# Routed tiles of a two-layer block: ScalarE's copies ahead of silu, and base rows in two tables

## The chip, the cores and the metric

The kernel runs on one core of one Trainium2 chip. The metric is the device time of one execution in microseconds. A core has TensorE (PE in the profile; PEld is its weight load), VectorE (DVE), ScalarE (ACT), GpSimd (POOL) and SyncE (SP). They run side by side and meet only at semaphores. SP and POOL issue the DMAs here.

## What is computed

Two layers of gated cross-attention, each followed by a mixture of experts, on 1,024 tokens (16 x 64) of 256 columns. The change lies in the last part, the experts of layer 1. Each token takes its two best of eight experts. All experts share a base weight, and each adds a product of rank 64 to it:

```python
base_g = x @ base_gate            # 256 -> 896
base_u = x @ base_up
for e in range(8):
    g = base_g + x @ gate_A[e] @ gate_B[e] * 0.25
    u = base_u + x @ up_A[e] @ up_B[e] * 0.25
    h = silu(g) * u
    oe = h @ base_down + h @ down_A[e] @ down_B[e] * 0.25
    out = out + we[..., None] * oe   # we: the routing weight, 0 if e isn't one of the token's two
x = x + tanh(g_ffn[1]) * out
```

## The kernel before

Each engine has one program, written out by hand in its own block; the order of the lines is the order of its work. `Banks` and `Stage` count how often each of the eight PSUM banks was filled and emptied, and `wait_full`, `wait_emptied` and `claim` wait on those counts.

**The dense stage.** For each of the eight token tiles of 128 rows TensorE computes the base products g and u, each in a half of 512 columns (G0) and a half of 384 (G1): `g0`, `u0`, `g1`, `u1`. ScalarE copies them from PSUM into `gu_rows` (`dense_out`, L1028), and SP stores a whole tile, 896 KB, to the table `base_rows` in HBM (L651) once all four are copied. `gu_rows` has two slots in the space called `proj`.

**The routed stage.** The 2,048 pairs of token and expert are sorted by expert into `TILES1` = 23 tiles of 128 rows, one expert to a tile. POOL gathers a tile's token rows (`gather_x`, L782, 1 KB a row) and its base rows (`gather_base`, L786, 7 KB a row) by indirect DMA into two slots each, multiplies silu(g) by u in two halves (`hidden1`, L797), and adds the finished rows to `sum_rows` in HBM by an accumulating indirect DMA (`add_result`, L790). Its loop is unrolled, and its order is

```python
            for t in range(TILES1):
                if t + 2 < TILES1:
                    base_used(t)
                    gather_base(t + 2)
                if t + 3 < TILES1:
                    rows_turned(t + 1)
                    gather_x(t + 3)
                if t + 1 < TILES1:
                    hidden1(t + 1, 0)
                    hidden1(t + 1, 1)
                if t > 0:
                    add_result(t - 1)
```

`base_used(t)` waits until VectorE has added all four base parts of tile t. `rows_turned` waits for TensorE's transposes of a tile's rows.

TensorE, VectorE and ScalarE work in steps (`step1` of each); ten passes of a hardware loop hold two steps each, with steps ahead of it and behind it. In step t, TensorE does the first-half gate and up products of tile t+1 (L1528, L1529), transposes the hidden rows of tile t (L1154 on `early`; 4 blocks to bank 4, 3 to bank 5), transposes the rows of tile t+2 (L1154 on `rings`), does the second-half products of t+1, the products of rows t+2 with A (L1161), the down products of tile t (L1537; 12, then transposes, then 9), and the last product of tile t-1 (L1551, L1552). Matmuls of this stage work on a value split in two parts: ScalarE rounds a bank to the high part (`hidT_hi`, `xaT_hi`), VectorE subtracts it for the low part (`hidT_lo`, `xaT_lo`).

VectorE's step: add the base rows to the first half of tile t+1 (`add_base1`, L2037), the low part of the hidden rows (`hidT_lo`, L2069) with the second half's base add between its two halves, `haT_lo`, `xaT_lo`, the low part of the expert's down factor (`factor_low`, L2045, which begins with a load of the tile's expert number into a register), and the result row (`result1`, L2059).

ScalarE's step: a result row of tile t-1 (`inner_rows`), silu of the first half of tile t+1 (`silu1`, L1074), the copy of the first four hidden blocks (hT0, L850), the copy of the next rows (`next_rows`, L850 on `small_rings`), the copy of the last three hidden blocks (hT1), the copy behind the A products (`next_xa`, L1064), silu of the second half, the down factor's high part (`factor_high`, L1091, with a load of the expert number), and two small copies.

In the trace's names `early` holds silu(g) and the hidden rows, `rings` the gathered token rows, `small_rings` the turned rows and the A products.

Of the kernel before, what the change touches and what calls it, by code (L numbers as in the profile page):

```python
# [7 lines left out]
F32 = mybir.dt.float32  # L8
# [7 lines left out]
P = 128  # L16
# [88 lines left out]
def flamingo_two_layers(nc, x, ctx_tokens, g_xattn, g_ffn, l0x, l0f, l1x, l1f, out):  # L105
# [30 lines left out]
    token_rows = nc.dram_tensor("token_rows", (T, D), F32, kind="Internal").ap()  # L136
    base_rows = nc.dram_tensor("base_rows", (T, 2 * F1), F32, kind="Internal").ap()
    sum_rows = nc.dram_tensor("sum_rows", (T + P, D), F32, kind="Internal").ap()

    with ExitStack() as stack:  # L140
# [3 lines left out]
        def sem(name):  # L144
            return stack.enter_context(nc.semaphore(name))
# [274 lines left out]
        xn1_stored, base_stored = sem("xn1_stored"), [sem(f"base_stored{s}") for s in range(2)]  # L420
        gu_loaded = [sem(f"gu_loaded{s}") for s in range(2)]
        x1_loaded = [sem(f"x1_loaded{s}") for s in range(2)]
# [86 lines left out]
        def in_ffn1(name, t, lead):  # L509
# [9 lines left out]
            return ffn1_tail, f"{name}_{at - 2 * LOOPS1 + lead}", 0  # L519


        inputT0 = [xnT, qT, *(r.rearrange("p a d -> p (a d)").rearrange("p (k t) -> p k t", k=KD) for r in (o_tok, y_tok))]
# [9 lines left out]
        def _(sp):  # L532
# [114 lines left out]
            for t in range(NT):  # L647
                for half in range(2):
                    for name in ("g", "u"):
                        dense1.wait_emptied(sp, f"{name}{half}_{t}")  # L650
                sp.dma_start(base_rows[bass.ts(t, P), :],  # L651
                             gu_rows[:, t % 2, :, :].rearrange("p a f -> p (a f)")).then_inc(base_stored[t % 2], 16)

# [9 lines left out]
        def _(pool):  # L663
# [115 lines left out]

            gu_flat = gu_rows.rearrange("p s a f -> p s (a f)")  # L780

            def gather_x(t):  # L782
                pool.indirect_dma_start(xrow[:, t % 2, :], None, token_rows,  # L783
                                        bass.IndirectOffsetOnAxis(ap=gather_ids[:, t:t + 1], axis=0)).then_inc(x1_loaded[t % 2], 16)

            def gather_base(t):  # L786
                pool.indirect_dma_start(gu_flat[:, t % 2, :], None, base_rows,
                                        bass.IndirectOffsetOnAxis(ap=gather_ids[:, t:t + 1], axis=0)).then_inc(gu_loaded[t % 2], 16)

# [14 lines left out]

            def base_used(t):
                for half in range(2):
                    for n in ("g", "u"):
                        stage, name, i = in_ffn1(f"{n}{half}", t, 1)
                        stage.wait_emptied(pool, name, i)

# [9 lines left out]
            for s in range(2):  # L820
                pool.wait_ge(base_stored[s], 16 * (NT // 2))
            gather_base(0)
            gather_base(1)
            pool.wait_ge(y_added, 16 * 2)
# [4 lines left out]
            rows_turned(0)  # L829
            gather_x(2)  # L830
            hidden1(0, 0)
            hidden1(0, 1)
            for t in range(TILES1):
                if t + 2 < TILES1:
                    base_used(t)
                    gather_base(t + 2)
                if t + 3 < TILES1:
                    rows_turned(t + 1)
                    gather_x(t + 3)
                if t + 1 < TILES1:  # L840
# [7 lines left out]
        def _(act):  # L848
# [179 lines left out]
            def dense_out(t):  # L1028
                if t >= 2:
                    act.wait_ge(base_stored[t % 2], 16 * (t // 2))  # L1030
                for half, (lo, hi) in enumerate(((0, G0), (G0, F1))):
                    for a, name in enumerate(("g", "u")):
                        dense1.wait_full(act, f"{name}{half}_{t}")
                        if (half, name) == (1, "u") and t + 2 < NT:
                            dense_hi(t + 2)
                        dense1.empty(copy(gu_rows[:, t % 2, a, lo:hi], psum[4 * (t % 2) + 2 * half + a][:, 0:hi - lo]),
                                     f"{name}{half}_{t}")
# [52 lines left out]

            def factor_high(g, t):  # L1091

                e = act.value_load(tile_expert[0:1, bass.ds(t + TILES0, 1)], min_val=0, max_val=E - 1)
                at = (g % 2) * (R + D)
                copy(down_hi[:, :, at:at + R], wdA1[:, bass.ds(e * (FB1 * R), FB1 * R)].rearrange("p (f r) -> p f r", f=FB1)
                     ).then_inc(wdA_hi_ready, 1)

            def step1(stage, i, r, t, G=True, N=True, done=True):

                g, d, n, f = r + 1, r, r + 2, r - 1  # L1100
                if done:
                    inner_rows(stage, i, f, t - 1)
                if G:
                    silu1(stage, i, 0, g)
                stage.wait_full(act, f"hT0_{d}", i)
                copy(hidT_hi[:, 0:4, :], psum[4][:, 0:4 * P].rearrange("p (f t) -> p f t", f=4)).then_inc(hT_hi_ready, 1)
                if N:
                    next_rows(stage, i, n)
                stage.wait_full(act, f"hT1_{d}", i)
                copy(hidT_hi[:, 4:FB1, :], psum[5][:, 0:(FB1 - 4) * P].rearrange("p (f t) -> p f t", f=FB1 - 4)  # L1110
                     ).then_inc(hT_hi_ready, 1)
                if N:
                    next_xa(stage, i, n)
                if G:
                    silu1(stage, i, 1, g)
                if done:
                    if G:
                        factor_high(g, t + 1)
                    next_haT(stage, i, f)
                if N:  # L1120
                    next_xaT(stage, i, n)
# [7 lines left out]
            act.wait_ge(parts_ready, PARTS)  # L1129
            factor_high(0, 0)  # L1130
# [4 lines left out]
            factor_high(1, 1)  # L1135
            act.wait_ge(weights_ready, 1)
# [494 lines left out]
        def _(dve):  # L1631
# [400 lines left out]
            def add_base1(stage, i, half, g, landed):  # L2032
                lo, hi = (0, G0) if half == 0 else (G0, F1)
                dve.wait_ge(gu_loaded[g % 2], landed)
                for a, (name, dst) in enumerate((("g", act_g), ("u", hid))):
                    stage.wait_full(dve, f"{name}{half}_{g}", i)
                    stage.empty(tt(dst[:, g % 2, lo:hi], psum[2 * half + a][:, 0:hi - lo], gu_rows[:, g % 2, a, lo:hi], ALU.add),  # L2037
                                f"{name}{half}_{g}")
# [5 lines left out]

            def factor_low(g, t):  # L2045

                e = dve.value_load(tile_expert[0:1, bass.ds(t + TILES0, 1)], min_val=0, max_val=E - 1)
# [14 lines left out]
            def step1(stage, i, r, t, landed, G=True, N=True, done=True):  # L2062

                g, d, n, f = r + 1, r, r + 2, r - 1
                if G:
                    add_base1(stage, i, 0, g, landed)
                for half, (lo, hi) in enumerate(((0, 4), (4, FB1))):
                    dve.wait_ge(hT_hi_ready, t * 2 + (half + 1))
                    stage.empty(tt(hidT_lo[:, lo:hi, :], psum[4 + half][:, 0:(hi - lo) * P].rearrange("p (f t) -> p f t", f=hi - lo),  # L2069
                                   hidT_hi[:, lo:hi, :].bitcast(F32), ALU.subtract), f"hT{half}_{d}")  # L2070
                    if half == 0 and G:
                        add_base1(stage, i, 1, g, landed)
                if done:
                    inner_low(stage, i, f, t - 1)
                if N:
                    next_xaT(stage, i, n, t + 3)
                if done:
                    if G:
                        factor_low(g, t + 1)
                    result1(stage, i, f, t - 1)  # L2080
# [3 lines left out]
            dve.wait_ge(y_added, 16 * 2)  # L2084
            factor_low(0, 0)
# [3 lines left out]
            factor_low(1, 1)  # L2089
            step1(ffn1_first, 0, 0, 0, 16, done=False)  # L2090
# [37 lines left out]
```

## Time and profile before

| | before |
|---|---|
| median of three runs | 596.66 us (591.54 to 596.99) |
| profiled execution | 594.93 us, its span 592.9 us |
| PE busy | 456.4 us, 77% of the span |
| DVE busy | 317.1 us, 53% |
| ACT busy | 252.5 us, 43% |
| POOL busy | 193.9 us, 33% |
| mean granted TensorE clock | 0.892 |

The span runs from the first to the last instruction; the device time has some 2 us around it. Busy shares are means over stages with different limits. The routed stage takes about the last 200 us. Register, semaphore and branch instructions aren't counted as busy, and "issue" is idle time for which the profile shows no wait. TensorE's matmuls are pipelined, so their modelled durations overlap.

### The profile page before, as it was taken

The numbers are of one execution on the slowest core, as the hardware profiler recorded it, in microseconds if no ns is written. First come the engines' busy times: TensorE is split into PE (matmuls) and PEld (weight loads), VectorE is DVE, ScalarE is ACT, GpSimd is POOL, SyncE is SP. The second block draws the span as 40 slices with busy tenths as digits, with TensorE's granted clock in tenths as the row PEclk, the third lists the DMA queues.
The fourth block names the chain that finished last, engine by engine and source line by source line (L and its number), as shares of the span: only waits on it lengthen the run. The fifth ranks groups of instructions, "written<-read, shape, count | busy, mean of one in ns | idle before, by whom it ended". The sixth has DMA issues, their size and how long they took to land.

```text
span 592.9 us, 9431 instructions
## 1 busy us (share of the span) xinstructions
PE 456.4 (77%) x2639; PEld 354.9 (60%) x2640; DVE 317.1 (53%) x711; ACT 252.5 (43%) x554; POOL 193.9 (33%) x193
## 2 busy tenths in 40 slices
PE   2598977657987887077885699859999899999980
PEld 2455744545544443065663688749778788888870
DVE  5876677455211223446664348335666666666650
ACT  2646845223322223023440246635555555555540
POOL 4000000012930000534000200165777777777732
PEclk9978999567998999578997589958999999999995
DMA  7990000023795221289800424554555555565423
GB/s 219 372 323 2 18 0 0 0 82 106 258 343 170 71 71 54 79 185 213 170 1 1 142 89 162 204 195 143 132 129 150 156 151 159 159 159 155 137 36 88
DMA packets 39525, 78.29 MB, mean 132 GB/s; under 512 B 4616, under 2 KB 31248, under 8 KB 39440
## 3 DMA queue, kind: packets, MB, share of 16 engines
q0 software_dynamic: 11840, 45.36, 28.3%
q1 hardware_dynamic: 27664, 32.67, 16.6%
q8 instruction: 11, 0.18, 0.1%
q14 instruction: 10, 0.08, 0.0%
HBM read 58.22 MB, written 20.84 MB: 133 GB/s over the span
## 4 chain that ended last, share of the span: by engine, by line
PE 39%; DMA 14%; issue 14%; DVE 12%; ACT 9%; POOL 8%; POOLq 0%; DVEq 0%; SPq 0%; ACTq 0%
PE bank L1161 14%; DMA proj<-base_rows,gather_ids 8%; PE bank L1154 7%; PE bank L1333 6%; ACT att L882 5%; POOL early L802 3%; DMA rings<-expert_inputs 3%; PE bank L1483 2%; POOL sum_rows L794 2%; PE bank L1485 2%; PE bank L1484 2%; DMA sum_rows<-yrow,add_ids 2%; PE bank L1537 2%; DMA x_and_xn<-in_x 1%; DVE wB_parts L1920 1%
## 5 line engine op out<-in xcount | busy, mean ns | idle before, releaser
L711 POOL TENSOR_TENSOR rstd<-var_eps,minus_half 128x8 f32<-128x8 f32 x4 | 6.6, 1661 | 172.2 <-DVE var_eps L1682 172.2
L1333 PE MATMUL bank<-region,small_rings 128*128 (+1 forms) x96 | 52.5, 633 | 6.8 <-issue 5.7
L2037 DVE TENSOR_TENSOR early<-bank,proj 128x512 f32<-128x512 f32 (+1 forms) x92 | 52.9, 617 | 6.0 <-DMA proj<-base_rows,gather_ids 3.9
L1154 PE MATMUL bank<-ident,rings 128*128 128x128 f32 x166 | 32.2, 301 | 30.4 <-issue 20.8
L1537 PE MATMUL bank<-base_down_hi,hidT_hi 128*128 128x320 f32 x161 | 53.5, 333 | 1.8 <-DVE hidT_lo L2069 1.8
L802 POOL TENSOR_TENSOR early<-early 128x512 f32<-128x512 f32 (+1 forms) x46 | 52.6, 1167 | 6.3 <-ACT early L1074 5.4
L794 POOL DMA_INDIRECT sum_rows<-yrow,add_ids x23 | 37.0, 1609 | 40.4 <-DVE yrow L2059 37.3
L1537 PE MATMUL bank<-base_down_hi,hidT_lo 128*128 128x320 f32 x161 | 49.8, 309 | 0.0
L1154 PEld LDWEIGHTS bank<-ident,early 128*128 128x128 f32 x241 | 30.5, 153 | 32.2 <-issue 23.1
L1537 PE MATMUL bank<-base_down_lo,hidT_hi 128*128 128x320 f32 x161 | 49.7, 309 | 0.0
L1154 PE MATMUL bank<-ident,early 128*128 128x128 f32 x241 | 39.3, 296 | 11.9 <-POOL tile_expert L671 9.1
L1154 PEld LDWEIGHTS bank<-ident,rings 128*128 128x128 f32 x166 | 21.1, 153 | 35.0 <-issue 26.4
L783 POOL DMA_INDIRECT rings<-token_rows,gather_ids x23 | 22.5, 977 | 55.2 <-DVE wB_parts L1920 48.6
L1074 ACT ACTIVATE early<-early 128x512 f32<-128x512 f32 (+1 forms) x46 | 26.4, 575 | 31.8 <-DVE early L2037 31.8
L1528 PE MATMUL bank<-wB_parts,xaT_hi 128*128 x92 | 38.5, 418 | 1.2 <-DVE xaT_lo L2042 1.2
L850 ACT ACTIVATE proj<-bank 128x512 f32<-128x512 f32 (+3 forms) x48 | 24.8, 533 | 34.4 <-PE bank L1154 22.4
L2069 DVE TENSOR_TENSOR hidT_lo<-bank,hidT_hi 128x512 fp32r<-128x512 f32 (+1 forms) x46 | 28.5, 620 | 13.6 <-ACT hidT_hi L850 13.6
L1529 PE MATMUL bank<-wB_parts,xaT_lo 128*128 x92 | 35.0, 380 | 0.0
L954 ACT ACTIVATE early<-bank 128x256 f32<-128x256 f32 x24 | 9.2, 384 | 59.0 <-PE bank L1333 59.0
L1537 PEld LDWEIGHTS bank<-base_down_hi,hidT_hi 128*128 128x128 f32 x161 | 30.3, 188 | 2.3 <-issue 2.3
L882 ACT ACTIVATE att<-bank,bk_heads,headmask 128x256 f32<-128x256 f32 x64 | 29.7, 622 | 3.9 <-PE bank L1161 3.9
L1161 PE MATMUL bank<-turned,proj 128*128 128x256 f32 x96 | 28.0, 451 | 4.2 <-ACT turned L850 4.1
(277 smaller groups left out, 1082.8 us busy)
## 6 DMA issues: line engine op xcount, KB each, us to landing
base_rows<-proj SPq DMA_DIRECT2D x8, 896.0 KB, 3.5
region<-in_L_ffn_gate_B POOLq DMA_DIRECT2D x2, 1792.0 KB, 16.3
region<-in_L_ffn_up_B POOLq DMA_DIRECT2D x2, 1792.0 KB, 33.3
rings<-expert_inputs SPq DMA_DIRECT2D x24, 128.0 KB, 2.1
expert_outputs<-yrow SPq DMA_DIRECT2D x24, 128.0 KB, 1.7
expert_inputs<-yrow SPq DMA_DIRECT2D x2, 1024.0 KB, 8.0
region<-in_L_ffn_gate_w SPq DMA_DIRECT2D x2, 1024.0 KB, 9.3
region<-in_L_ffn_up_w SPq DMA_DIRECT2D x2, 1024.0 KB, 10.1
```

The lines of the kernel that those rows point to most:

```text
L794: pool.indirect_dma_start(sum_rows, bass.IndirectOffsetOnAxis(ap=add_ids[:, t:t + 1], axis=0), yrow[:, t % 2, :], None, compute_op=ALU.add ...
L802: pool.tensor_tensor(hid[:, t % 2, lo:hi], act_g[:, t % 2, lo:hi], hid[:, t % 2, lo:hi], ALU.mult).then_inc(hid1_ready, 1)
L882: ins = act.activation(kT_heads[:, m, :, h, :], psum[5][:, bass.ts(m, 2 * P)].rearrange("p (b s) -> p b s", b=4), ACT.Identity, bias=bk_he ...
L1074: act.activation(act_g[:, g % 2, lo:hi], act_g[:, g % 2, lo:hi], ACT.Silu).then_inc(silu1_ready, 1)
L1154: ins = pe.transpose(out[0:blk.shape[1], at:at + rows], blk, idt[0:rows, 0:rows])
L1161: ins = pe.matmul(out, lhsT, rhs, start=(n == 0), stop=(n == len(pairs) - 1))
L1333: ins = pe.matmul(psum[bank][:, 0:2 * F0], xT[:, s, k, :], wgu0[:, bass.ds(e * (KD * 2 * F0) + k * 2 * F0, 2 * F0)], start=(k == 0), stop= ...
L1528: pe.matmul(out, xaT_hi[:, g % 2, a, :], wB1_r[:, cols], start=True, stop=False)
L1529: stage.filled(pe.matmul(out, xaT_lo[:, g % 2, a, :], wB1_r[:, cols], start=False, stop=True), f"{name}{half}_{g}")
L1537: ins = pe.matmul(psum[6][:, at:at + R + D], h[:, f, :], w[:, f, at:at + R + D], start=(f == 0 and w is down_hi and h is hidT_hi), stop=(f ...
L2037: stage.empty(tt(dst[:, g % 2, lo:hi], psum[2 * half + a][:, 0:hi - lo], gu_rows[:, g % 2, a, lo:hi], ALU.add), f"{name}{half}_{g}")
L2069: stage.empty(tt(hidT_lo[:, lo:hi, :], psum[4 + half][:, 0:(hi - lo) * P].rearrange("p (f t) -> p f t", f=hi - lo), hidT_hi[:, lo:hi, :].b ...
```

## The change

ScalarE's step does the hT0 copy, the next rows' copy and the hT1 copy first, and then the silu of the first half. The loads of the expert number leave `factor_high` and `factor_low`: ScalarE does its load ahead of the hT0 copy, VectorE between the first base add and `hidT_lo`.

`base_rows` becomes two tables, of 1,024 columns (g and u of the first half) and of 768. `gu_rows` keeps its two slots; each now holds g0, u0, g1, u1 one after another. SP stores each half when its own two copies are done, so 16 stores take the place of 8. POOL gathers each half with a DMA and a semaphore of its own, so 46 gathers take the place of 23. The second half's gather for tile t+2 stands where the whole gather stood. The first half's gather for tile t+3 stands behind the row gather, ahead of the multiplies; it waits for VectorE's first-half add of tile t+1. VectorE waits for each half's own gather.

```diff
-    base_rows = nc.dram_tensor("base_rows", (T, 2 * F1), F32, kind="Internal").ap()
+    base_rows = [nc.dram_tensor(f"base_rows{half}", (T, 2 * n), F32, kind="Internal").ap() for half, n in enumerate((G0, G1))]
...
+        def base_part(slot, half, a):
+
+            n, at = (G0, 0) if half == 0 else (F1 - G0, 2 * G0)
+            return gu_flat[:, slot, at + a * n:at + (a + 1) * n]
...
             for t in range(NT):
-                for half in range(2):
+                for half, at in ((0, slice(0, 2 * G0)), (1, slice(2 * G0, 2 * F1))):
                     for name in ("g", "u"):
                         dense1.wait_emptied(sp, f"{name}{half}_{t}")
-                sp.dma_start(base_rows[bass.ts(t, P), :],
-                             gu_rows[:, t % 2, :, :].rearrange("p a f -> p (a f)")).then_inc(base_stored[t % 2], 16)
+                    sp.dma_start(base_rows[half][bass.ts(t, P), :], gu_flat[:, t % 2, at]).then_inc(base_stored[t % 2], 16)
...
-            def gather_base(t):
-                pool.indirect_dma_start(gu_flat[:, t % 2, :], None, base_rows,
-                                        bass.IndirectOffsetOnAxis(ap=gather_ids[:, t:t + 1], axis=0)).then_inc(gu_loaded[t % 2], 16)
+            def gather_base(t, half):
+                at = slice(0, 2 * G0) if half == 0 else slice(2 * G0, 2 * F1)
+                pool.indirect_dma_start(gu_flat[:, t % 2, at], None, base_rows[half],
+                                        bass.IndirectOffsetOnAxis(ap=gather_ids[:, t:t + 1], axis=0)
+                                        ).then_inc(gu_loaded[t % 2][half], 16)
...
-            def base_used(t):
-                for half in range(2):
-                    for n in ("g", "u"):
-                        stage, name, i = in_ffn1(f"{n}{half}", t, 1)
-                        stage.wait_emptied(pool, name, i)
+            def base_used(t, half):
+                for n in ("g", "u"):
+                    stage, name, i = in_ffn1(f"{n}{half}", t, 1)
+                    stage.wait_emptied(pool, name, i)
...
             for s in range(2):
-                pool.wait_ge(base_stored[s], 16 * (NT // 2))
-            gather_base(0)
-            gather_base(1)
+                pool.wait_ge(base_stored[s], 32 * (NT // 2))
+            for t in range(2):
+                for half in range(2):
+                    gather_base(t, half)
...
             gather_x(2)
+            base_used(0, 0)
+            gather_base(2, 0)
             hidden1(0, 0)
             hidden1(0, 1)
             for t in range(TILES1):
                 if t + 2 < TILES1:
-                    base_used(t)
-                    gather_base(t + 2)
+                    base_used(t, 1)
+                    gather_base(t + 2, 1)
                 if t + 3 < TILES1:
                     rows_turned(t + 1)
                     gather_x(t + 3)
+                    base_used(t + 1, 0)
+                    gather_base(t + 3, 0)
...
 # ScalarE's step
-                if G:
-                    silu1(stage, i, 0, g)
+                if done and G:
+                    e_g = factor_expert(t + 1)
                 stage.wait_full(act, f"hT0_{d}", i)
                 copy(hidT_hi[:, 0:4, :], psum[4][:, 0:4 * P].rearrange("p (f t) -> p f t", f=4)).then_inc(hT_hi_ready, 1)
...
                      ).then_inc(hT_hi_ready, 1)
+                if G:
+                    silu1(stage, i, 0, g)
                 if N:
                     next_xa(stage, i, n)
...
 # VectorE's step
             def add_base1(stage, i, half, g, landed):
-                dve.wait_ge(gu_loaded[g % 2], landed)
+                dve.wait_ge(gu_loaded[g % 2][half], landed)
...
                 if G:
                     add_base1(stage, i, 0, g, landed)
+                if done and G:
+                    e_g = factor_expert(t + 1)
```

## Rows read from the trace of the kernel before

**Rows 1.** Table of stretches: stretch in us, busy us (x instructions), granted clock, DMA share, GB/s
```profile
core 0: us, PE busy (x) PEld busy (x) DVE busy (x) ACT busy (x) POOL busy (x), PEclk, DMA share, GB/s
500.00:558.00 58.00, 53.92 (x354) 47.71 (x353) 38.42 (x75) 32.20 (x81) 42.79 (x38) 1.00 0.55 157
```

**Rows 2.** Waits, 432 to 558: who waited for whom; total us, times, longest
```profile
POOL sum_rows L794 <- DVE yrow L2059: 24.1, 17, 1.9
...
PE bank L1161 <- ACT small_rings L850: 9.7, 15, 1.0
...
DVE early L2037 <- DMA proj<-base_rows,gather_ids: 3.6, 9, 0.7
```

**Rows 3.** Timeline of TensorE: start us, us, operation, [idle before <- releaser]
```profile
455.57 0.98 PE L1154 MATMUL bank<-ident,early 128*128 128x128 f32 x7
...
457.97 0.71 PE L1161 MATMUL bank<-att,small_rings 128*128 x4 [0.50 <-ACT small_rings L850]
...
463.07 0.96 PE L1154 MATMUL bank<-ident,early 128*128 128x128 f32 x7
```

**Rows 4.** Timeline of ScalarE, the same step
```profile
456.31 0.63 ACT L1074 ACTIVATE early<-early 128x512 f32<-128x512 f32 x1 [1.41 <-DVE early L2037]
456.85 0.58 ACT L850 ACTIVATE hidT_hi<-bank 128x512 fp32r<-128x512 f32 x1
457.33 0.38 ACT L850 ACTIVATE small_rings<-bank 128x256 f32<-128x256 f32 x1
457.59 0.49 ACT L850 ACTIVATE hidT_hi<-bank 128x384 fp32r<-128x384 f32 x1
```

**Rows 5.** Timeline of VectorE, the same step and the end of the last
```profile
454.20 0.81 DVE L2050 TENSOR_TENSOR base_down_lo<-att,base_down_hi 128x448 fp32r<-128x448 f32 x1 [0.45 <-issue]
454.93 0.47 DVE L2059 SCALAR_TENSOR_TENSOR yrow<-bank,slot_w,yrow 128x256 f32<-128x256 f32 x1
455.59 1.29 DVE L2037 TENSOR_TENSOR early<-bank,proj 128x512 f32<-128x512 f32 x2 [0.18 <-DMA proj<-base_rows,gather_ids]
457.47 0.69 DVE L2069 TENSOR_TENSOR hidT_lo<-bank,hidT_hi 128x512 fp32r<-128x512 f32 x1 [0.59 <-ACT hidT_hi L850]
```

**Rows 6.** Timeline of POOL, one tile, and the nineteenth scatter-add
```profile
455.69 1.61 POOL L794 DMA_INDIRECT sum_rows<-yrow,add_ids  x1 [1.17 <-DVE yrow L2059]
457.60 0.98 POOL L787 DMA_INDIRECT proj<-base_rows,gather_ids  x1 [0.31 <-issue]
458.89 0.96 POOL L783 DMA_INDIRECT rings<-token_rows,gather_ids  x1 [0.30 <-PE bank L1161]
459.88 2.25 POOL L802 TENSOR_TENSOR early<-early 128x512 f32<-128x512 f32 x2
463.48 1.61 POOL L794 DMA_INDIRECT sum_rows<-yrow,add_ids  x1 [1.35 <-DVE yrow L2059]
...
557.75 1.61 POOL L794 DMA_INDIRECT sum_rows<-yrow,add_ids  x1 [1.17 <-DVE yrow L2059]
```

**Rows 7.** DMA issues, 432 to 558: queue, count, median us to landing
```profile
proj<-base_rows,gather_ids POOLq DMA_INDIRECT x17, 5.5
```

**Rows 8.** Timeline of POOL, head of the routed stage
```profile
388.90 0.95 POOL L787 DMA_INDIRECT proj<-base_rows,gather_ids  x1 [4.30 <-DMA base_rows<-proj]
...
397.04 2.22 POOL L802 TENSOR_TENSOR early<-early 128x512 f32<-128x512 f32 x2 [0.58 <-ACT early L1074]
399.41 0.95 POOL L787 DMA_INDIRECT proj<-base_rows,gather_ids  x1
```

**Rows 9.** Timeline of TensorE, hidden-row transposes of the first three tiles
```profile
401.07 1.70 PE L1154 MATMUL bank<-ident,early 128*128 128x128 f32 x7
...
408.93 0.98 PE L1154 MATMUL bank<-ident,early 128*128 128x128 f32 x7
...
416.01 0.96 PE L1154 MATMUL bank<-ident,early 128*128 128x128 f32 x7
```

**Rows 10.** Timeline of TensorE, down products of the last tile but one
```profile
567.74 0.38 PE L1537 MATMUL bank<-base_down_hi,hidT_hi 128*128 128x320 f32 x1 [1.08 <-DVE hidT_lo L2069]
```

More of the change, by code:

```diff
@@ L420, in flamingo_two_layers @@
         xn1_stored, base_stored = sem("xn1_stored"), [sem(f"base_stored{s}") for s in range(2)]
-        gu_loaded = [sem(f"gu_loaded{s}") for s in range(2)]
+        gu_loaded = [[sem(f"gu_loaded{s}_{half}") for half in range(2)] for s in range(2)]
         x1_loaded = [sem(f"x1_loaded{s}") for s in range(2)]
@@ L519, in in_ffn1 @@
             return ffn1_tail, f"{name}_{at - 2 * LOOPS1 + lead}", 0
+        def base_part(slot, half, a):
+            n, at = (G0, 0) if half == 0 else (F1 - G0, 2 * G0)
+            return gu_flat[:, slot, at + a * n:at + (a + 1) * n]
+        gu_flat = gu_rows.rearrange("p s a f -> p s (a f)")
         inputT0 = [xnT, qT, *(r.rearrange("p a d -> p (a d)").rearrange("p (k t) -> p k t", k=KD) for r in (o_tok, y_tok))]
@@ L1029, in dense_out @@
                 if t >= 2:
-                    act.wait_ge(base_stored[t % 2], 16 * (t // 2))
+                    act.wait_ge(base_stored[t % 2], 32 * (t // 2))
                 for half, (lo, hi) in enumerate(((0, G0), (G0, F1))):
@@ L1035, in dense_out @@
                             dense_hi(t + 2)
-                        dense1.empty(copy(gu_rows[:, t % 2, a, lo:hi], psum[4 * (t % 2) + 2 * half + a][:, 0:hi - lo]),
+                        dense1.empty(copy(base_part(t % 2, half, a), psum[4 * (t % 2) + 2 * half + a][:, 0:hi - lo]),
                                      f"{name}{half}_{t}")
@@ L1089, in next_haT, with factor_expert, factor_high @@
                 copy(haT_hi[:, f % 2, :], psum[4][:, 0:P]).then_inc(haT_hi_ready, 1)
-            def factor_high(g, t):
-                e = act.value_load(tile_expert[0:1, bass.ds(t + TILES0, 1)], min_val=0, max_val=E - 1)
+            def factor_expert(t):
+                return act.value_load(tile_expert[0:1, bass.ds(t + TILES0, 1)], min_val=0, max_val=E - 1)
+            def factor_high(g, e):
                 at = (g % 2) * (R + D)
@@ L1117, in step1 @@
                     if G:
-                        factor_high(g, t + 1)
+                        factor_high(g, e_g)
                     next_haT(stage, i, f)
@@ L1129, in _ @@
             act.wait_ge(parts_ready, PARTS)
-            factor_high(0, 0)
+            factor_high(0, factor_expert(0))
             silu1(ffn1_head, 0, 0, 0)
@@ L1134, in _ @@
             next_xaT(ffn1_head, 0, 1)
-            factor_high(1, 1)
+            factor_high(1, factor_expert(1))
             act.wait_ge(weights_ready, 1)
@@ L2033, in add_base1 @@
                 lo, hi = (0, G0) if half == 0 else (G0, F1)
-                dve.wait_ge(gu_loaded[g % 2], landed)
+                dve.wait_ge(gu_loaded[g % 2][half], landed)
                 for a, (name, dst) in enumerate((("g", act_g), ("u", hid))):
                     stage.wait_full(dve, f"{name}{half}_{g}", i)
-                    stage.empty(tt(dst[:, g % 2, lo:hi], psum[2 * half + a][:, 0:hi - lo], gu_rows[:, g % 2, a, lo:hi], ALU.add),
+                    stage.empty(tt(dst[:, g % 2, lo:hi], psum[2 * half + a][:, 0:hi - lo], base_part(g % 2, half, a), ALU.add),
                                 f"{name}{half}_{g}")
@@ L2043, in next_xaT, with factor_expert, factor_low @@
                                xaT_hi[:, n % 2, :, :].bitcast(F32), ALU.subtract), f"xaT_{n}")
-            def factor_low(g, t):
-                e = dve.value_load(tile_expert[0:1, bass.ds(t + TILES0, 1)], min_val=0, max_val=E - 1)
+            def factor_expert(t):
+                return dve.value_load(tile_expert[0:1, bass.ds(t + TILES0, 1)], min_val=0, max_val=E - 1)
+            def factor_low(g, t, e):
                 at = (g % 2) * (R + D)
@@ L2078, in step1 @@
                     if G:
-                        factor_low(g, t + 1)
+                        factor_low(g, t + 1, e_g)
                     result1(stage, i, f, t - 1)
@@ L2084, in _ @@
             dve.wait_ge(y_added, 16 * 2)
-            factor_low(0, 0)
+            factor_low(0, 0, factor_expert(0))
             for half in range(2):
@@ L2088, in _ @@
             next_xaT(ffn1_head, 0, 1, 2)
-            factor_low(1, 1)
+            factor_low(1, 1, factor_expert(1))
             step1(ffn1_first, 0, 0, 0, 16, done=False)
```

1 line of the change is left out of this document (removed).

## The prediction

> **What bounds the kernel now.** I read the table of stretches first, then the waits of the routed loop, then one tile step on each engine in the timeline, and last the landings, the loop's head and its tail. In the table the reader is to see that the routed tiles run with TensorE busy 53.92 of 58 us at full granted clock and POOL busy 42.79 [rows 1]. TensorE is close to being the bound, POOL is the next fullest, and POOL's share does not count its issue gaps.
>
> A tile step is the time from one set of hidden-row transposes to the next: 455.57 to 463.07, 7.50 us, in the one I follow [rows 3]. Over the 13 tiles from 455.69 to 557.75, POOL's accumulating scatter repeats every 102.06 / 13 = 7.85 us [rows 6]. That mean is what the change can move.
>
> TensorE has one regular gap in a step: the xA products (L1161) start after 0.50 us idle, waiting for ScalarE's copy of the next rows [rows 3]. Over the loop it is 9.7 us in 15 waits, 0.61 per tile when spread over 16 [rows 2]. ScalarE's timeline shows why: it does silu of half 0, the hT0 copy, the copy of the rows, the hT1 copy, in that order, and that silu begins only after 1.41 us of waiting for VectorE's base add [rows 4]. VectorE comes late to this add: it loads an expert number (0.45 us, shown as issue), subtracts the down factor, finishes a result row, and then in this step waits 0.18 us for the gathered base rows [rows 5]. The gather's lateness itself is 3.6 us over the whole stretch [rows 2].
>
> POOL's timeline shows its order: scatter-add, base gather, row gather, two multiplies, then idle 1.17 to 1.35 us until VectorE's result row [rows 6]; together 24.1 us in 17 waits, 1.42 a tile [rows 2]. That idle is POOL's only reserve.
>
> **The change part by part.** *ScalarE's order.* The copies need only transposes that TensorE finishes at the start of the step, and they no longer stand behind the add and the silu. The hT0 copy can then begin no later than the silu did (456.31), so the rows' copy begins at about 456.8 where it began at 457.33 [rows 4]; the 0.50 us gap before the xA products closes. An unstalled step of this loop exists: 408.93 to 416.01, 7.08 us [rows 9]. The mean of 7.85 less 0.61 gives 7.24. So TensorE alone would need about 7.2 us a tile. Upper bound: the gap stays (7.85), if the down products, next in TensorE's order, wait for VectorE's hidT_lo, which stays behind the 1.29 us base add [rows 5].
>
> The silu of half 0 now ends near 456.3 + 0.48 + 0.26 + 0.49 + 0.63 = 458.2 (the three copies at their spacing, then the silu) where it ended at 456.94 [rows 4]. POOL, which needs it, begins to multiply at 459.88 [rows 6]. The delay is covered by 1.7 us; without that cover it would cost 1.2 us a tile. The xA copy behind the silu begins about 458.2; the same copy stood behind the rows' copy and TensorE's products before, so it comes no later.
>
> *Expert numbers loaded earlier.* On VectorE the load leaves the place ahead of the down factor, where it costs 0.45 us of idle time, for a place behind the base add, where VectorE idled 0.59 us anyway [rows 5]. The result row comes up to 0.45 us sooner. What this buys is POOL's scatter-add earlier, if POOL still waits for it. On ScalarE the load moves ahead of the hT0 wait, where the engine idled (1.41 us before the silu) [rows 4]. I take nothing for both; if the idle time on VectorE is gone, 0.45 us falls on hidT_lo, inside the bound above.
>
> *Two base tables.* Every tile gets a further indirect DMA on POOL, placed with its two waits between the row gather and the multiplies. The wait for VectorE's base add is already satisfied: that add starts near the hidden-row transposes (455.59, for 1.29 us), and POOL reaches the new gather only behind two others, after 459.88 [rows 5, 6]. Queued behind it are both multiplies and the scatter-add, so the gather's own price counts in full. Its price: base gather to row gather is 1.29 us apart (0.98 and a gap of 0.30), for 7 KB a row; the row gather, 1 KB a row, takes 0.96 [rows 6]. Bytes hardly matter, so a half costs 0.97 and a gap of 0.30: 1.27.
>
> POOL's chain per tile is now 1.91 (scatter-add to gather) + 1.29 + 0.99 + 2.25 (multiplies) = 6.44 us [rows 6]; with 1.27 it is 7.71. The least turn from a multiply to an indirect DMA is 399.41 - 399.26 = 0.15 us [rows 8], so a POOL that never waits takes 7.86 us a tile. It takes the reserve of 1.42 down to nothing. Bounds: the gap could be hidden (0.97, cycle 7.56), the turn could be the 0.29 us from the result row's end (455.40) to the scatter-add (455.69) [rows 5, 6] (cycle 8.00), and the new gather could cost what the dearest indirect DMA does, 1.61 + 0.30 = 1.91 (cycle 8.64 with the longer turn). I take 7.86, because the two gathers are the nearest rows.
>
> A rule of the Trainium skill stands against this price (DMA: Bandwidth & Descriptors, section on the anatomy of a DMA on the gpsimd path): descriptor generation is small, and many descriptors can be issued before their cost shows. By it the third gather is nearly free on POOL and TensorE's 7.24 us would rule; the rows have 0.96 to 0.98 us busy and 0.30 of gap for each, so I go by the rows, and the rule is the second case below.
>
> The landing of the halves is no term: the 896 KB gather lands in 5.5 us [rows 7]. The half-0 gather goes out a good tile before its add; half 1 is smaller than the whole, is issued at the same place as before, and its add comes after half 0's. So the 3.6 us of VectorE's waits go, but off the path. SP issues 16 stores for 8; its next work after them is the wait for the end, and each half goes out when its own copies are done.
>
> *Head.* Ahead of the first multiply POOL issues three more gathers (two at the start, one behind the row gather): 3 x 1.27 = 3.8 us. Part comes back: the last store is 384 of 896 columns and should free POOL's 4.30 us wait sooner (estimate: 1 us of it, bounds 0 and 2), and POOL waited 0.58 us for the silu [rows 8]. So the first multiplies move from 397.04 by 3.8 - 1.0 - 0.6 = 2.2 us and end near 401.5. TensorE transposes at 401.07 and needs only the first half then [rows 9]. Cost 0.3 us, bounds 0 and 1.1.
>
> *Tail.* In the last tiles POOL has fewer gathers and TensorE leads again. There the 1.08 us before the down products at 567.74, which hang on silu, hT0 copy and hidT_lo in turn [rows 10], should go: -1.0 us, bounds 0 and -1.5.
>
> **Sum.** 17 tiles between the second and the nineteenth scatter-add at 7.86 - 7.85 = +0.01: +0.2; head +0.3; tail -1.0. Together -0.5 us on the profiled execution's 594.93 (a span of 592.9 and 2.0 around it): 594.4. The median of the three runs is 1.7 above that execution, so a median could read 594.4 to 596.1; I give 595.3. TensorE's gap goes, and POOL takes it over as a wait of TensorE's transposes for the multiplies.
>
> **The rivals.**
> *POOL takes over* (forecast): by its own bounds of turn, head and tail, 593 to 600. Whether VectorE's hidT_lo keeps TensorE's gap open doesn't matter here, since TensorE waits for POOL in any case.
> *TensorE sets the pace.* The third gather is hidden on POOL. 17 x -0.61 = -10.4, with tail and head: 594.93 - 11.1 = 583.8. For it: TensorE is the fullest engine, and POOL spans are rough. Against it: multiplies begin 0.03 us after a gather ends (458.89 + 0.96 to 459.88), so POOL does hold its line for the gather [rows 6]. With only the gap hidden (7.56): 589.
> *Slower: the third gather is dear.* One mechanism, in POOL's queue between row gather and multiplies: the gather costs 1.91, not 1.27. The cycle is 8.64, +0.79 x 17 = +13.4, less 0.7: 607.6. It decides by over 1% from a cycle of 8.2. For it: indirect DMAs do not all have one price, and nothing is left of POOL's reserve. Against it: 0.98 and 0.96 at seven times the bytes; the dear one accumulates.
> *The change doesn't act:* the new order leaves the gap as it is. POOL still sets 7.86, so the time is that of the forecast; it has no chance of its own.
>
> **Chances and range.** Forecast 0.62, TensorE's pace (gap or whole gather hidden) 0.20, dear gather 0.18. A measurement of this kernel tells about 1% (6 us) from no change, so faster 0.20, same 0.62, slower 0.18. The range takes the forecast's 593 to 600 and about half of each other case: 585 to 603.
>
> **What would show it.** Right: 46 base gathers of about 0.97 us; the scatter-add's idle time falls from 1.42 to under 0.4 us a tile; the gap before the xA products nearly gone; TensorE's hidden-row transposes wait for POOL's multiply, some 0.5 us a tile; VectorE's wait for base rows gone; scatter-adds 7.8 to 8.0 us apart. Wrong: scatter-adds 7.3 us apart with POOL still idle (the gather hides), or 8.3 and more, or POOL waiting for a silu, which I priced at nothing.

## The result, and the profile after

The changed kernel takes 609.82 us (median of four runs, 607.47 to 614.76), the kernel before 596.83 beside it: a ratio of 1.0265, 95% interval 1.0219 to 1.0311. It is slower, by more than my range allowed. The profiled execution after takes 607.47 us with a span of 605.7, which is 12.8 us over the span before.

| scatter-adds | before | after | difference |
|---|---|---|---|
| start of the span to the second | 424.02 us | 423.57 us | -0.45 |
| second to nineteenth (17 tiles) | 133.73 | 149.00 | +15.27 |
| nineteenth to the end | 35.15 | 33.13 | -2.02 |

All of the loss lies in the repeating tiles: 15 of the 17 spacings are 8.85 to 9.06 us, two are 7.87 and 7.88. The table of stretches, which answers to [rows 1], and the waits of 432 to 558, which answer to [rows 2], give the first picture (columns as there):

```profile
500.00:558.00 58.00, 48.86 (x310) 41.68 (x310) 48.33 (x68) 29.58 (x73) 44.45 (x40) 1.00 0.53 132
```

```profile
POOL sum_rows L800 <- DVE yrow L2075: 15.4, 13, 1.4
PE bank L1168 <- DVE yrow L2075: 14.9, 13, 1.2
```

TensorE lost 5 us of busy time in 58, and VectorE gained 10, although it issues 68 instructions where it had 75. POOL still waits for VectorE's result row, 1.1 to 1.2 us a tile, and now TensorE waits for that row too. The waits for ScalarE's rows' copy (9.7 us before) and for gathered base rows (3.6) are gone. The group of costliest instructions names what grew on VectorE, and confirms the price of a gather:

```profile
L2066 DVE TENSOR_TENSOR base_down_lo<-att,base_down_hi 128x448 fp32r<-128x448 f32 x23 | 61.9, 2693 | 3.1 <-ACT base_down_hi L860 3.1
L792 POOL DMA_INDIRECT proj<-base_rows,gather_ids x46 | 44.6, 970 | 19.3 <-issue 6.9
```

The view of that tile's instructions gives minimum, median and maximum in ns, for the kernel before:

```profile
L2050 DVE TENSOR_TENSOR base_down_lo<-att,base_down_hi x23: 624/626/1947, 393.7 to 571.0; 128x448 fp32r<-128x448 f32 x23
```

and for the kernel after:

```profile
L2066 DVE TENSOR_TENSOR base_down_lo<-att,base_down_hi x23: 616/3369/3512, 390.6 to 583.7; 128x448 fp32r<-128x448 f32 x23
```

The same subtraction, `factor_low`, takes 0.62 us at best in both, and 3.4 us in most tiles after. The timelines of POOL, VectorE and TensorE show when. They answer to [rows 6], [rows 5] and [rows 3], and hold one good tile and the held one behind it.

```profile
464.53 2.25 POOL L808 TENSOR_TENSOR early<-early 128x512 f32<-128x512 f32 x2
466.95 1.62 POOL L800 DMA_INDIRECT sum_rows<-yrow,add_ids  x1 [0.17 <-issue]
468.87 0.99 POOL L792 DMA_INDIRECT proj<-base_rows,gather_ids  x1 [0.30 <-DVE early L2051]
470.17 0.96 POOL L787 DMA_INDIRECT rings<-token_rows,gather_ids  x1 [0.31 <-ACT early L1084]
471.43 0.94 POOL L792 DMA_INDIRECT proj<-base_rows,gather_ids  x1 [0.30 <-issue]
472.39 2.26 POOL L808 TENSOR_TENSOR early<-early 128x512 f32<-128x512 f32 x2
475.82 1.62 POOL L800 DMA_INDIRECT sum_rows<-yrow,add_ids  x1 [1.17 <-DVE yrow L2075]
```

```profile
463.87 0.62 DVE L2066 TENSOR_TENSOR base_down_lo<-att,base_down_hi 128x448 fp32r<-128x448 f32 x1
464.78 0.48 DVE L2075 SCALAR_TENSOR_TENSOR yrow<-bank,slot_w,yrow 128x256 f32<-128x256 f32 x1 [0.29 <-PE bank L1566]
...
471.94 3.21 DVE L2066 TENSOR_TENSOR base_down_lo<-att,base_down_hi 128x448 fp32r<-128x448 f32 x1
475.07 0.47 DVE L2075 SCALAR_TENSOR_TENSOR yrow<-bank,slot_w,yrow 128x256 f32<-128x256 f32 x1
```

```profile
473.85 0.65 PE L1168 MATMUL bank<-ident,early 128*128 128x128 f32 x4
475.59 0.55 PE L1168 MATMUL bank<-ident,early 128*128 128x128 f32 x3 [1.09 <-DVE yrow L2075]
```

In the good tile the subtraction (463.87 to 464.49) is over 0.04 us before POOL starts to multiply. In the tile behind it the subtraction starts at 471.94, POOL multiplies from 472.39 to 474.65, and the subtraction ends at 475.15, 0.50 us behind the multiplies. Those keep their 2.25 us; only VectorE is held. Here the two engines meet without a semaphore, other than the opening has it, and so the hold shows in an instruction's duration and in no row of the waits.

In 13 of the 17 tiles the subtraction starts 0.62 to 0.66 us ahead of the multiplies, as long as it takes alone, and is held all the same, as in this tile on VectorE and on POOL:

```profile
480.64 3.38 DVE L2066 TENSOR_TENSOR base_down_lo<-att,base_down_hi 128x448 fp32r<-128x448 f32 x1
```

```profile
481.27 2.25 POOL L808 TENSOR_TENSOR early<-early 128x512 f32<-128x512 f32 x2
```

The good tile's lead is 0.66 us too, so a start ahead of the multiplies doesn't decide. Why two of the 17 tiles come clear is not shown.

This closes a loop. Multiplies end, subtraction ends 0.50 us later, the result row behind it ends at 475.54, and POOL's scatter-add starts 0.28 us after that: 0.50 + 0.39 + 0.28 = 1.17 us, the idle time in the scatter-add's row. The next gathers and multiplies stand behind the scatter-add, and those multiplies hold the next subtraction. A turn costs POOL's chain plus 1.17: 1.92 + 1.30 + 1.26 + 0.96 + 2.26 + 1.17 = 8.87 us. Before, by the same count with two gathers, it was 6.44 + 1.17 = 7.61. TensorE's last three hidden-row transposes need the bank that the result row empties, and so wait 1.09 us.

The Trainium skill says in GPSIMD Engine Reference (1. Specifications and 8. Key points) that GpSimd shares its SBUF interfaces with VectorE and that there is contention with VectorE instructions that have two SBUF inputs. The subtraction has two, and the trace agrees: 3.21 us beside the multiplies, 0.62 without them.

### The profile page after: what moved, and what is told of

It is laid out like the page before. It is cut to its first block, busy times and chain, and to the rows that moved or that the text cites. A ratio compares the mean times of both kernels' runs of the same rounds, so it can differ in the third digit from the quotient of the medians.

```text
span 605.7 us, 9462 instructions
## 1 busy us (share of the span) xinstructions
PE 460.4 (76%) x2639; PEld 354.3 (58%) x2640; DVE 358.0 (59%) x711; ACT 252.0 (42%) x554; POOL 215.8 (36%) x216
## 4 chain that ended last, share of the span: by engine, by line
PE 52%; DVE 15%; issue 13%; ACT 10%; DMA 4%; DVEq 3%; POOL 2%; POOLq 0%; SPq 0%; ACTq 0%
PE bank L1175 16%; PE bank L1168 10%; PE bank L1551 7%; PE bank L1347 7%; ACT att L892 5%; DVE base_down_lo L2066 2%; PE bank L1497 2%; PE bank L1499 2%; PE bank L1498 2%; PE bank L1542 2%; PE bank L1543 2%; DVEq L2060 2%; DMA rings<-expert_inputs 2%; DMA x_and_xn<-in_x 1%; DVE wB_parts L1934 1%
## 5 line engine op out<-in xcount | busy, mean ns | idle before, releaser
L1168 PE MATMUL bank<-ident,early 128*128 128x128 f32 x241 | 43.5, 301 | 32.4 <-DVE yrow L2075 18.1
L2066 DVE TENSOR_TENSOR base_down_lo<-att,base_down_hi 128x448 fp32r<-128x448 f32 x23 | 61.9, 2693 | 3.1 <-ACT base_down_hi L860 3.1
L792 POOL DMA_INDIRECT proj<-base_rows,gather_ids x46 | 44.6, 970 | 19.3 <-issue 6.9
L860 ACT ACTIVATE hidT_hi<-bank 128x512 fp32r<-128x512 f32 (+1 forms) x46 | 24.8, 542 | 32.8 <-PE bank L1168 32.7
L1888 DVE COPY rings<-bank 128x256 f32<-128x256 f32 x24 | 10.2, 425 | 39.1 <-PE bank L1168 39.1
```

The source lines that it names most:

```text
L792: pool.indirect_dma_start(gu_flat[:, t % 2, at], None, base_rows[half], bass.IndirectOffsetOnAxis(ap=gather_ids[:, t:t + 1], axis=0)).then ...
L860: return act.activation(dst, src, ACT.Copy)
L1168: ins = pe.transpose(out[0:blk.shape[1], at:at + rows], blk, idt[0:rows, 0:rows])
```

## The experiments

My theory from these rows is the held subtraction and its loop. The rivals are that a gather is dearer than I priced, that one of the two reorderings does harm by itself, and that TensorE's or ScalarE's step sets the time. "Cycle" is the mean spacing of scatter-adds from the third to the nineteenth (before 7.84, after 8.76). Earlier stages differ by a few us between executions, so a cycle and a time needn't match exactly.

### Which part of the change

**The two tables alone** (ScalarE's order and the loads put back; SP, POOL and the slots as after):

```diff
+                if G:
+                    silu1(stage, i, 0, g)
                 stage.wait_full(act, f"hT0_{d}", i)
...
-                if G:
-                    silu1(stage, i, 0, g)
                 if N:
                     next_xa(stage, i, n)
```

> The two base tables alone: ScalarE's order and the loads of the expert number stay as in the kernel before. Theory 'lockout': VectorE's subtraction for the down factor (two inputs from SBUF) makes no headway while POOL multiplies; that closes a loop of scatter-add, gathers, multiplies, subtraction, result row, scatter-add, whose length is POOL's chain plus 1.17 us. With three gathers 7.71 + 1.17 = 8.88 us a tile: 607 to 612 us, the subtraction at 2 to 3.4 us in nearly every tile. Rival 'scatter floor' (a scatter-add can't start less than 1.17 us after a multiply, whatever VectorE does): the same 8.88 and 607 to 612, with the subtraction at 0.6. Rival 'late silu' (ScalarE's new order delays POOL and VectorE): 594 to 598 here, as the order is the old one.

616.26 us, ratio 1.0368 (1.0316 to 1.0421). The subtraction's median is 2.02 us, the cycle 8.92, and the scatter-add waits the 1.17 us again:

```profile
454.69 1.62 POOL L800 DMA_INDIRECT sum_rows<-yrow,add_ids  x1 [1.17 <-DVE yrow L2069]
463.57 1.62 POOL L800 DMA_INDIRECT sum_rows<-yrow,add_ids  x1 [1.17 <-DVE yrow L2069]
```

The tables alone cost more than the whole change, and a little more than expected, so the loss is theirs. In the loop the two reorderings together give back 0.16 us a tile (8.92 to 8.76); which of them does is not separated. In the profiled executions another 4.5 us lie ahead of the second scatter-add (428.02 us against 423.57).

**ScalarE's order alone** (the first diff the other way round, on the kernel before):

> ScalarE's copies ahead of silu alone; one base table, loads in their old place. Lockout: the loop is 6.44 + 1.17 = 7.61 us a tile where the mean was 7.85; -4 us in the loop and -1 in the tail, 590 to 593, the subtraction stretched in most tiles, and TensorE's gap ahead of the xA products moved rather than gone. Scatter floor: the same 7.61, subtraction at 0.6. Late silu: 604 or more. If TensorE alone set the pace: 7.24 us a tile, 584.

591.03 us, ratio 0.9947 (0.9915 to 0.9978); cycle 7.66 with 14 of 16 spacings at 7.61 to 7.64. Time and cycle are as expected. I had expected TensorE's gap ahead of the xA products to move; it is gone, and the loop's 7.61 stops the gain.

**The loads alone:**

```diff
+                if done and G:
+                    e_g = factor_expert(t + 1)
                 for half, (lo, hi) in enumerate(((0, 4), (4, FB1))):
...
-                        factor_low(g, t + 1)
+                        factor_low(g, t + 1, e_g)
```

> The kernel before with the expert number loaded earlier on both engines, nothing else. Lockout: VectorE's subtraction starts 0.45 us sooner and so runs into POOL's multiplies more often (1.2 us and more instead of 0.62), but the loop of two gathers stays at 7.61 us: 7.6 to 7.85 a tile, 592 to 597. If the loads' move is what costs in the change: over 603.

592.33 us, ratio 0.9949 (0.9918 to 0.9981), cycle 7.76, as expected. The subtraction's median grows from 0.63 to 0.96 us (I had expected 1.2 and more), since nothing holds it back from the multiplies now, and yet the kernel is not slower.

**The change without its tables** (both edits above):

> The change without its two tables: ScalarE's copies ahead of silu and the expert numbers loaded earlier, base rows in one table with one gather per tile. By the theory of the held subtraction POOL's chain is 6.44 us and the loop closes at 6.44 + 1.17 = 7.61: scatter-add gaps of 1.17 in every tile, cycle 7.61 to 7.76, subtraction's mean 1 to 1.6 us, time 588 to 592. If the reordering of ScalarE or the loads made the kernel slower by themselves: 600 or above.

590.9 us, ratio 0.9944 (0.9915 to 0.9973). The subtraction's median is 1.68 us, the scatter-add's idle time 1.17 in most tiles, the cycle 7.66. No reordering does harm, and the loop at 7.61 holds wherever the load stands.

### Is it the held subtraction

**One SBUF input, in the kernel after.** The subtraction becomes a product with 0 of the same size, which reads one operand from SBUF. The low part of the experts' first down factor is left out by that.

```diff
-                tt(down_lo[:, :, at:at + R], wdA1[...],
-                   down_hi[:, :, at:at + R].bitcast(F32), ALU.subtract).then_inc(wdA_lo_ready, 1)
+                ts(down_lo[:, :, at:at + R], wdA1[...], 0.0, None, ALU.mult).then_inc(wdA_lo_ready, 1)
```

> The changed kernel with the subtraction replaced by a product of the same tile with the constant 0, which reads one input from SBUF instead of two; it leaves out the low part of the experts' first down factor. Lockout, if it takes two SBUF inputs: the operation takes 0.4 to 0.7 us also beside a multiply, POOL never idles, 7.87 us a tile, 592 to 598. Lockout of any VectorE operation on SBUF: 3.3 us as before, 607 to 611. Scatter floor: 607 to 611 with the operation short. Late silu: 607 to 611.

594.58 us, ratio 1.0025 (0.9996 to 1.0054). Timelines of POOL and of VectorE:

```profile
476.73 2.26 POOL L808 TENSOR_TENSOR early<-early 128x512 f32<-128x512 f32 x2
479.15 1.62 POOL L800 DMA_INDIRECT sum_rows<-yrow,add_ids  x1 [0.17 <-issue]
```

```profile
476.28 0.61 DVE L2066 TENSOR_SCALAR base_down_lo<-att 128x448 fp32r x1
477.18 0.48 DVE L2075 SCALAR_TENSOR_TENSOR yrow<-bank,slot_w,yrow 128x256 f32<-128x256 f32 x1 [0.29 <-PE bank L1566]
```

The product starts 0.45 us ahead of the multiplies, exactly as the subtraction did, and runs across their start in its 0.61 us. POOL's idle time is 0.17 us, the cycle 7.88, and the time of the kernel before is back. A dear gather is excluded: all 46 gathers are still there at the same price. This is the decisive run.

**The same in the kernel before with ScalarE's order:**

> ScalarE's copies ahead of silu, one table, and VectorE's subtraction for the down factor replaced by a product with 0 of the same size, which has one input from SBUF (left out: the low part of the experts' first down factor). By the theory of the held subtraction the loop at 7.61 us opens: the operation lasts 0.61 us in every tile, scatter-add gaps vary with TensorE and are not 1.17 in every tile, cycle 7.2 to 7.4 with TensorE's own step as the bound, time 582 to 588. Rival: 7.61 to 7.66 is TensorE's or ScalarE's step and not the loop: cycle 7.6 to 7.7, time 590 to 592.

583.79 us, ratio 0.9816 (0.9747 to 0.9885); cycle 7.39, at the upper end of the 7.2 to 7.4 expected. The spacings go from a fixed 7.61 to 6.9 to 7.2 in every second tile, and the scatter-add's idle time varies from 0.44 to 2.19 us. In the other tiles VectorE waits for gathered base rows, 10.5 us in 13 waits. So the loop already bound the kernel before as soon as TensorE's gap was closed.

**The result row ahead of the subtraction, in the kernel after:** the subtraction stays, but nothing on the loop stands behind it.

```diff
                 if done:
+                    result1(stage, i, f, t - 1)
                     if G:
                         factor_low(g, t + 1, e_g)
-                    result1(stage, i, f, t - 1)
```

> The changed kernel with VectorE's result row ahead of the down factor's subtraction (the two swapped). Lockout: the result row no longer waits for POOL's multiplies, the loop is cut, POOL never idles: 7.87 us a tile, the scatter-add's idle time 0.2, 592 to 598; the subtraction itself is still stretched. Scatter floor: idle stays 1.17, 8.87 a tile, 607 to 611. Late silu: 607 to 611.

599.74 us, ratio 1.0091 (1.0060 to 1.0122): most of the loss is gone, not all. Timelines of POOL and VectorE:

```profile
469.23 2.26 POOL L808 TENSOR_TENSOR early<-early 128x512 f32<-128x512 f32 x2
471.65 1.82 POOL L800 DMA_INDIRECT sum_rows<-yrow,add_ids  x1 [0.17 <-issue]
```

```profile
470.20 1.78 DVE L2066 TENSOR_TENSOR base_down_lo<-att,base_down_hi 128x448 fp32r<-128x448 f32 x1
```

The subtraction is still held: it ends at 471.98, 0.49 us behind the multiplies. POOL's idle time is 0.17, so the loop is open. The cycle is 8.07 and not 7.87, because the scatter-add that starts in the last 0.33 us of the held subtraction takes 1.82 us instead of 1.62. I had not expected that.

**The first half's gather behind the multiplies, in the kernel after**, to fill the 1.17 us:

```diff
-                    base_used(t + 1, 0)
-                    gather_base(t + 3, 0)
...
                     hidden1(t + 1, 1)
+                if t + 3 < TILES1:
+                    base_used(t + 1, 0)
+                    gather_base(t + 3, 0)
```

> The changed kernel with the first half's gather moved behind the multiplies, ahead of the scatter-add. Lockout: the gather (0.15 + 0.94 + 0.30 us) runs while VectorE finishes the held subtraction and the result row, so the loop costs 6.44 us plus the larger of 1.17 and 1.39: 7.83 us a tile, 592 to 598. If the third gather adds to the loop wherever it stands: 8.87, 607 to 611.

600.0 us, ratio 1.0099 (1.0071 to 1.0126), cycle 8.11. POOL:

```profile
476.46 2.27 POOL L808 TENSOR_TENSOR early<-early 128x512 f32<-128x512 f32 x2
478.90 1.18 POOL L792 DMA_INDIRECT proj<-base_rows,gather_ids  x1 [0.16 <-issue]
480.38 1.62 POOL L800 DMA_INDIRECT sum_rows<-yrow,add_ids  x1 [0.30 <-issue]
```

The gather does go into the hold, and 0.65 of the 0.92 us lost per tile go with it. The expected cycle was 7.83. Most of that miss is the gather that starts beside the held subtraction: 1.18 us instead of 0.95.

### What beats both kernels

**The result row first, in the kernel before** (the same swap):

> The kernel before with VectorE's result row ahead of the down factor's subtraction, nothing else. Lockout: the loop that set 7.61 us in every second tile is cut, but TensorE's gap ahead of the xA products stays and VectorE's base add now stands right behind the subtraction: 7.4 to 7.8 us a tile, 588 to 596. If the lockout did nothing in the kernel before: 596 and the same 7.85 a tile.

603.75 us, ratio 1.0201 (1.0143 to 1.0258). My expectation of 588 to 596 and a cycle of 7.4 to 7.8 missed; the cycle is 8.33. TensorE:

```profile
459.30 0.71 PE L1161 MATMUL bank<-att,small_rings 128*128 x4 [0.89 <-ACT small_rings L850]
467.69 0.71 PE L1161 MATMUL bank<-att,small_rings 128*128 x4 [1.40 <-ACT small_rings L850]
```

With the old order of ScalarE the base add releases the silu, and the silu the rows' copy. Load and subtraction (0.4 + 0.6 us) now stand directly ahead of that add, so the gap before the xA products grows from 0.50 to 0.9 to 1.4 us. The subtraction isn't held at all here (median 0.63). A swap that opens one loop lengthened another path.

**ScalarE's order and the result row first:**

> ScalarE's copies ahead of silu and VectorE's result row ahead of the down factor's subtraction; one base table, 23 gathers. Lockout: the loop through POOL is cut, POOL needs about 6.6 to 6.8 us a tile and idles, and TensorE sets the pace at 7.1 to 7.4 us a tile: 581 to 587 us, 0.975 to 0.985 of the kernel before. If something else than the lockout closed the loop: 7.6 a tile, 590 to 594, as with the copies alone.

588.76 us, ratio 0.9923 (0.9902 to 0.9944), cycle 7.46, a little slower than expected. VectorE and TensorE show what is left:

```profile
445.43 0.63 DVE L2050 TENSOR_TENSOR base_down_lo<-att,base_down_hi 128x448 fp32r<-128x448 f32 x1 [0.48 <-issue]
```

```profile
447.90 0.42 PE L1537 MATMUL bank<-base_down_hi,hidT_hi 128*128 128x320 f32 x1 [0.21 <-DVE hidT_lo L2069]
```

The load's 0.48 us now delays the base add, hidT_lo and TensorE's down products.

**With the loads moved early as well**, one table:

> One table as before; ScalarE's copies ahead of silu, VectorE's result row ahead of the down factor's subtraction, and the expert numbers loaded earlier on both engines. With copies and result row alone (cycle 7.46 us) VectorE still idled 0.39 to 0.48 us ahead of the subtraction, at the load, and TensorE's down products waited about as long for hidT_lo. If that wait is what sets 7.46: cycle 7.05 to 7.2, no idle time ahead of the subtraction, time 580 to 586 (23 tiles by 0.3 to 0.4 us less than 588.8). Rival: the load is hidden and TensorE's own step sets 7.46: cycle 7.4 to 7.5, 587 to 590. Rival of the held subtraction: without the load it comes into the multiplies (its mean 2 us or more) and the time is 590 or above.

585.85 us, ratio 0.9867 (0.9814 to 0.9920): 1.3% below the kernel before, a small gain with an interval clear of 1, and the lowest time here of a kernel that leaves nothing out. Timelines of VectorE and POOL:

```profile
458.10 0.42 DVE L2046 TENSOR_TENSOR xaT_lo<-bank,xaT_hi 128x256 fp32r<-128x256 f32 x1
...
466.31 0.48 DVE L2065 SCALAR_TENSOR_TENSOR yrow<-bank,slot_w,yrow 128x256 f32<-128x256 f32 x1 [0.81 <-PE bank L1556]
466.71 0.62 DVE L2056 TENSOR_TENSOR base_down_lo<-att,base_down_hi 128x448 fp32r<-128x448 f32 x1
468.43 1.29 DVE L2041 TENSOR_TENSOR early<-bank,proj 128x512 f32<-128x512 f32 x2 [1.10 <-DMA proj<-base_rows,gather_ids]
```

```profile
457.03 2.26 POOL L802 TENSOR_TENSOR early<-early 128x512 f32<-128x512 f32 x2
460.12 1.74 POOL L794 DMA_INDIRECT sum_rows<-yrow,add_ids  x1 [0.83 <-DVE yrow L2065]
```

The idle time ahead of the subtraction is gone and nearly every second spacing is 6.96 to 7.11 us. The mean is 7.33, above the 7.05 to 7.2 expected, because in the other tiles VectorE waits up to 1.1 us for gathered base rows (waits of 1.10 and 1.04 us stand in the spacings of 8.11 and 8.05): exactly the wait that two tables remove, now on the path. Two tables with this same order are the run at 8.07 above; POOL's chain with three gathers, 7.88 where nothing held it, is longer than 7.33.

## Why the prediction was wrong, point by point

- **"It takes the reserve of 1.42 down to nothing": this step failed.** The 1.17 us of [rows 6] was not a reserve but the part of a loop that comes back whole after a longer chain. With it, the cycle is 7.70 + 1.17 = 8.87; "the least turn from a multiply to an indirect DMA", 0.15 us, comes back as 0.16 to 0.17 only where POOL's next DMA doesn't hang on a result row behind a held subtraction. For the same "17 tiles" that is 17 x (8.87 - 7.85) = +17.3 us, less 2.0 for the two tiles at 7.88: +15.3, as measured, in place of +0.2.
- The signs were in my rows and I passed over them. The 1.17 is the least idle time there, and in the whole timeline seven of the 19 scatter-adds up to 557.75 have 1.16 or 1.17; a floor repeated so exactly points to a chain that runs from the multiplies themselves. The subtraction of [rows 5] takes 0.81 us where its median is 0.63, and ends 0.49 us behind the multiplies of that tile (455.01 against 455.69 - 1.17 = 454.52).
- **"A POOL that never waits takes 7.86 us": right as a price, shown by one run.** With the hold taken away the cycle is 7.88 and the time 594.58, where I forecast 595.3. The gather's price (0.97 and 0.30, in the sum 1.27) was right: 46 gathers of 0.970 us.
- The rule that I set against that price, from the Trainium skill's DMA: Bandwidth & Descriptors (section on the anatomy of a DMA on the gpsimd path), that descriptor generation is small and many descriptors can be issued before their cost shows, would have made the third gather nearly free. The measurement decides for the rows: 0.97 us on POOL and 0.30 of gap, with a half row as with a whole one.
- **The slower rival named the wrong mechanism.** "The third gather is dear" put 607.6 us near the measured time, for a reason that the trace denies. What it had right is the place, POOL's queue, and that the scatter-add comes late.
- **ScalarE's order: right.** TensorE's gap before the xA products is gone, and alone this edit gives 0.5%. The bound "the gap stays" did not come about. The 7.24 us that I gave TensorE alone wasn't reached as a mean; with the loop open the nearest cycles are 7.33 and 7.39.
- **Loads: "I take nothing for both" was right for the time** (0.9949 alone), but I looked only at idle time and not at what the earlier subtraction meets. After the change it meets the whole multiply.
- **Head and tail.** The first multiplies start at 397.00, where they started at 397.04; +0.3 at the head was not seen, but POOL's first base gather started at 384.89 and not at 388.90, so this doesn't test the price of the three gathers ahead of them. The tail gave 2.0 us where I took 1.0; the 1.08 us of [rows 10] is 0.48 in TensorE's timeline after:

```profile
581.05 0.38 PE L1551 MATMUL bank<-base_down_hi,hidT_hi 128*128 128x320 f32 x1 [0.48 <-DVE hidT_lo L2087]
```

- Of the signs that I named, those for VectorE's wait, the xA gap and the gathers came; POOL's idle time "under 0.4" and spacings of 7.8 to 8.0 did not, and from 432 to 558 TensorE's transposes wait 14.9 us for the result row and only 4.1 for the multiply.

## What to carry to other kernels

When an engine's idle time has the same floor in tile after tile, follow it as a loop before calling it reserve: add up the chain from that engine round and back to it, and whatever lengthens the chain is paid in full. An instruction that is longer in some tiles than in others is the place to look for what holds it. A wait-free reordering should be tried apart from a change of data layout: here the one gave 0.5% and the other took 3.7%.

## What the runs showed of the hardware

- VectorE's 128x448 subtraction with two SBUF inputs makes no visible headway beside POOL's multiplies. Wherever it began, it ended 0.49 to 0.50 us behind them (3.21, 1.78 and 0.81 us long in three kernels), while the multiplies stayed at 2.25 us. A start up to 0.66 us ahead of the multiplies didn't free it.
- Two instructions with one input from SBUF met the multiplies and weren't held: the product took 0.61 us across the start of the multiplies, and the low part of the rows, a subtraction with one input from PSUM, took 0.42 us in their midst (458.10 against 457.03 to 459.29).
- An indirect DMA on POOL that starts while the subtraction still runs is longer: the scatter-add 1.82 and 1.74 us instead of 1.61, a gather 1.18 instead of 0.95. With ScalarE's order and the result row first, one scatter-add starts 0.08 us behind the subtraction and takes 2.04. In all three cases the scatter-add ends 1.49 to 1.50 us behind the subtraction's end. Where the subtraction starts within the scatter-add (445.43, the scatter-add from 445.23), it stays at 1.61. Why the order matters was not tried. VectorE and POOL, the case of 2.04:

```profile
542.42 0.62 DVE L2050 TENSOR_TENSOR base_down_lo<-att,base_down_hi 128x448 fp32r<-128x448 f32 x1 [0.39 <-issue]
```

```profile
542.50 2.04 POOL L794 DMA_INDIRECT sum_rows<-yrow,add_ids  x1 [1.23 <-DVE yrow L2059]
```
